# Attention stage: the rows of ones by transfer, the loads of K, Q and V spread between the rows of maxima

**Profiler page.** One profiled execution on the slowest core, in us unless ns is written; L12 is line 12 of the kernel. 1 busy time (PEld: TensorE's weight loads), 2 busy tenths in 40 slices (PEclk: granted clock), 3 DMA queues, 4 the chain that ended last, 5 costly groups with the idle time before them and its releaser, 6 DMA issues. The chain is left out here.

```text
span 2740.2 us, 37674 instructions
## 1 busy us (share of the span) xinstructions
PE 2396.3 (87%) x13418; PEld 1032.8 (38%) x13418; DVE 1976.9 (72%) x4137; ACT 1440.3 (53%) x2836; POOL 385.9 (14%) x439
## 2 busy tenths in 40 slices
PE   5745699999999999999999999983889897766798
PEld 3422233333333343333333333322444444544455
DVE  3315599999988888998889888502555555999676
ACT  1322356666777777777777777770112113544454
POOL 3241000000000001100000000010111111343342
PEclk9876799999999999999999999995999998888799
DMA  3543200000300000400000000002011000000001
GB/s 97 183 161 96 87 11 20 4 8 11 87 11 11 11 11 30 112 15 11 11 11 11 5 5 5 5 12 89 27 29 40 25 21 1 1 1 1 1 24 39
DMA packets 93530, 91.70 MB, mean 33 GB/s; under 512 B 10400, under 2 KB 80816, under 8 KB 93360
## 3 DMA queue, kind: packets, MB, share of 16 engines
q1 hardware_dynamic: 93360, 89.48, 10.6%
HBM read 55.37 MB, written 33.82 MB: 33 GB/s over the span
## 5 line engine op out<-in xcount | busy, mean ns | idle before, releaser
L718 DVE TENSOR_REDUCE mx<-ps 128x1 f32<-128x512 f32 (+3 forms) x2304 | 1307.0, 638 | 230.7 <-PE ps L651 131.4
L700 ACT ACTIVATE pb<-ps 128x512 f32<-128x512 f32 (+3 forms) x2304 | 1087.3, 589 | 552.2 <-PE ps L669 550.3
L669 PE MATMUL ps<-qb,kb 98*128 98x512 bf16 (+3 forms) x2304 | 803.9, 367 | 48.4 <-DMA qb<-cr 36.0
L648 PE MATMUL ps<-kb,qb 96*128 96x512 bf16 (+3 forms) x2304 | 791.4, 369 | 49.3 <-POOL kb L739 39.7
L684 PE MATMUL ps<-pb,vb 128*32 128x512 f32 (+2 forms) x4608 | 516.3, 566 | 1.1 <-POOL pb L745 1.1
L669 PEld LDWEIGHTS ps<-qb,kb 98*128 98x128 bf16 x2304 | 218.0, 97 | 437.2 <-ACT pb L700 225.5
L648 PEld LDWEIGHTS ps<-kb,qb 96*128 96x128 bf16 x2304 | 220.4, 98 | 388.2 <-DVE mx L718 215.0
L745 POOL TENSOR_SCALAR_AFFINE_SELECT pb<-pb 128x512 f32<-128x512 f32 x128 | 81.3, 635 | 1551.0 <-ACT pb L700 1550.8
L875 PE MATMUL ps<-w_e,xt_c 128*128 128x512 f32 x512 | 239.8, 617 | 21.9 <-ACT xt_c L989 21.9
L684 PEld LDWEIGHTS ps<-pb,vb 128*32 128x32 f32 x4608 | 120.7, 109 | 232.3 <-issue 133.2
L1348 DVE SCALAR_TENSOR_TENSOR w_inv<-col_inv,sc_inv,w_inv 128x64 f32<-128x64 f32 x512 | 152.7, 371 | 2.3
(11 more groups left out here) (253 smaller groups left out, 1894.4 us busy)
## 6 DMA issues: line engine op xcount, KB each, us to landing
kb<-k_parts SPq DMA_DIRECT2D x192, 64.0 KB, 2.7
qb<-q_parts SPq DMA_DIRECT2D x192, 64.0 KB, 2.4
v_ones<-v_a SPq DMA_DIRECT2D x8, 1024.0 KB, 6.5
vb<-v_ones SPq DMA_DIRECT2D x32, 256.0 KB, 3.3
attn_sums<-ob SPq DMA_DIRECT2D x32, 256.0 KB, 2.1
q_parts<-part SPq DMA_DIRECT2D x24, 256.0 KB, 2.6
k_parts<-part SPq DMA_DIRECT2D x24, 256.0 KB, 4.6
x_a<-in_L_attn_x SPq DMA_DIRECT2D x8, 512.0 KB, 4.4
```

Source lines behind the costliest of these rows:

```text
L648: mm = pe.matmul(ps[:, bank, 0:wide], qb[0:KROWS, n % QSLOTS, j, s * P:(s + 1) * P], kb[g % 2][0:KROWS, j, b * T:b * T + wide], start=True ...
L669: pe.matmul(ps[:, u % SSLOTS, o:T], kb[g % 2][0:SROWS, j, c * P:(c + 1) * P], qb[0:SROWS, n % QSLOTS, j, o:T], start=True, stop=True).then ...
L700: act.activation(pb[:, q % PSLOTS, j, o:T], ps[:, u % SSLOTS, o:T], ACT.Exp).then_inc(sem["probs"], 1)
L718: dve.tensor_reduce(mx[:, n % 2, j, s, b:b + 1], ps[:, bank, 0:wide], AX, ALU.max).then_inc(sem["max_used"], 1)
```

**Timings so far.**

| what | value |
|---|---|
| median of 3 runs | 2743.26 us (2740.97 to 2751.27) |
| the profiled execution | 2742.2 us, span 2740.2 us |
| busy over the span | PE 2396.3 us (87%), DVE 1976.9 (72%), ACT 1440.3 (53%), POOL 385.9 (14%) |
| 188.6 to 216.2 us | PE 0.00 us busy, DVE 0.00 |
| 230 to 242.3 us | PE 0.50 us busy, DVE 1.57 |
| 290 to 325 us | PE 10.40 us busy, DVE 9.51, granted clock 0.51 |
| 400 to 1750 us | PE 1344.82 us busy, DVE 1207.19, granted clock 1.00 |
| SyncE, loads of K and V of the second group | 56 transfers, issued from 287.19 us to 314.67 us |

**Computes.**

```python
x = L0_attn_x                                    # (1, 4096, 256)
x = x + _L0_attn_ref(_layernorm(x), Wq, Wk, Wv, Wout)   # causal softmax attention, 16 heads of 16
x = x + _L0_ffn_ref(_layernorm(x), ...)          # 8 experts, top 2
x = x + _L1_attn_ref(_layernorm(x), ...)         # landmark attention with a solve
x = x + _L1_ffn_ref(_layernorm(x), weight)

def _L0_attn_ref(x, Wq, Wk, Wv, Wout):
    q, k, v = (einsum('bld,dhe->blhe', x, W) for W in (Wq, Wk, Wv))
    a = einsum('bqhd,bkhd->bhqk', q, k) / Dh ** 0.5
    a = where(tril(ones), a, NEG_INF)
    o = einsum('bqhk,bkhd->bqhd', softmax(a), v)
    return einsum('blhe,hed->bld', o, Wout)
```

**Change tried.** The two rows of ones of each K buffer are now copied by four transfers (one a head) from a small tile `onesb`, which GpSimd sets. TensorE waits for them at the first score of the first and of the second group, and not ahead of its first product. Of the first group, only tiles 0, 1 and 2 are loaded ahead of the order; tile `n + 3` is loaded after the rows of maxima of tile `n` are sent. The loads of K and V of a later group are spread over the stores of five tiles (two tiles of keys after each of the first three, one after each of the last two).

```diff
--- before.py
+++ after.py
@@ -536,7 +536,7 @@
 def attend(nc, io, k, ps, scr):
     names = [f"k_in{i}" for i in range(NT)] + [f"v_in{i}" for i in range(NT)] + [f"q_in{i}" for i in range(QSLOTS)] + \
             [f"rows_in{i}" for i in range(QSLOTS)] + [f"stored{i}" for i in range(OSLOTS)] + \
-            ["scores", "probs", "cut", "summed", "max_ps", "max_used", "neg_max", "turned", "out_sb", "dve", "ones"]
+            ["scores", "probs", "cut", "summed", "max_ps", "max_used", "neg_max", "turned", "out_sb", "dve", "ones", "ones_b"]
     order = attend_order()
     ring = [st for st in order if st[0] in "mt"]
     ring_no = {u: i for i, u in enumerate(ring)}
@@ -558,6 +558,7 @@
         cb = sb("cb", [P, 2, SUB, G, 2], BF16)
         cr = sb("cr", [2 * G, 2, T], BF16)
         ob = sb("ob", [P, OSLOTS, T])
+        onesb = sb("onesb", [SROWS - KROWS, T], BF16)
 
         def uses(n, slots):
 
@@ -579,6 +580,11 @@
                         sp.dma_start(qb[r * DH:(r + 1) * DH, n % QSLOTS],
                                      qv[a, n // NT][:, :, ORDER[n] * T:(ORDER[n] + 1) * T]).then_inc(q_in[n % QSLOTS], 16)
 
+                def load_ones(p):
+                    for j in range(G):
+                        sp.dma_start(kb[p][KROWS:SROWS, j, :].rearrange("r (i n) -> r i n", n=T),
+                                     bc(onesb[:, :], 1, [SROWS - KROWS, NT, T])).then_inc(sem["ones"], 16)
+
                 def load_k(g, i):
                     if g:
                         sp.wait_ge(k_in[i], 96 * g)
@@ -600,22 +606,33 @@
                     for j in range(G):
                         sp.dma_start(qb[KROWS:SROWS, n % QSLOTS, j], cr[2 * j:2 * j + 2, n % 2]).then_inc(rows_in[n % QSLOTS], 16)
 
-                for i in range(NT):
+                def load_tile(i):
                     load_k(0, i)
                     load_q(i)
                     load_v(0, i)
+
+                load_tile(0)
+                load_tile(1)
+                sp.wait_ge(sem["ones_b"], 1)
+                load_ones(0)
+                load_tile(2)
                 for st in order:
                     n = st[1]
                     if st[0] == "t":
                         send_rows(n)
+                        if n + 3 < NT:
+                            load_tile(n + 3)
                     elif st[0] == "s" and G * CHUNK_NO[st[1:3]] + st[3] == G * LAST_CHUNK[n] + G - 1 and n + QSLOTS < NTL:
                         load_q(n + QSLOTS)
                     elif st[0] == "a" and CHUNK_NO[st[1:]] == LAST_CHUNK[n]:
                         store(n)
-                        if n == 1 or n % NT == NT - 1 and n // NT + 2 < NG:
-                            for i in range(NT):
-                                load_k(1 if n == 1 else n // NT + 2, i)
-                                load_v(1 if n == 1 else n // NT + 2, i)
+                        if n == 3:
+                            load_ones(1)
+                        for g in range(1, NG):
+                            m = n - (1 if g == 1 else (g - 1) * NT - 1)
+                            for i in ((0, 1), (2, 3), (4, 5), (6,), (7,))[m] if 0 <= m < 5 else ():
+                                load_k(g, i)
+                                load_v(g, i)
                 for n in range(NTL - OSLOTS, NTL):
                     sp.wait_ge(stored[n % OSLOTS], 16 * uses(n, OSLOTS))
 
@@ -634,7 +651,6 @@
                         pe.wait_ge(k_in[i], 96 * (g + 1))
                         seen_k.add((g, i))
 
-                pe.wait_ge(sem["ones"], 2)
                 for st in order:
                     n = st[1]
                     t, g = ORDER[n], n // NT
@@ -663,6 +679,8 @@
                         o = query_offset(n, c)
                         if c == 0 and j == 0:
                             pe.wait_ge(rows_in[n % QSLOTS], 64 * uses(n, QSLOTS))
+                            if n in (0, NT):
+                                pe.wait_ge(sem["ones"], 16 * G * (n // NT + 1))
                         keys_here(g, c // SUB)
                         if u >= SSLOTS:
                             pe.wait_ge(sem["probs"], u - SSLOTS + 1)
@@ -735,9 +753,8 @@
 
             @block.gpsimd
             def _(pool):
-                for p in range(2):
-                    pool.memset(kb[p][KROWS:SROWS, :, :], 1.0).then_inc(sem["ones"], 1)
-                    pool.wait_ge(sem["ones"], p + 1)
+                pool.memset(onesb[:, :], 1.0).then_inc(sem["ones_b"], 1)
+                pool.wait_ge(sem["ones_b"], 1)
                 for i, q in enumerate(CUT):
                     n, c = CHUNKS[q]
                     pool.wait_ge(sem["probs"], G * (q + 1))
```

**After the run.** Change in run time: -1.6%.

The changed kernel took 2701.3 us, median of 4 runs (2696.92 to 2701.73), beside 2743.16 us for the kernel before on the same chip: a ratio of 0.984, 95% interval 0.9821 to 0.9859. (The two medians alone give 0.985.) The profiled execution has a span of 2699.2 us, against 2740.2 before.

What follows compares the result with a forecast made beforehand. Waits held the kernel where the change acts, with TensorE the bound once the attention stage runs. 19 + 9 + 21 - 3 + 2 = 48 us, so 2743 - 48 = 2695 us, range 2683 to 2711.

Steps and rivals of the forecast that it cites:

- The bound: Attention stage: TensorE, 1344.8 us busy of the 1350 from 400 to 1750, sets the pace; time gained at the start reaches the end.
- The start of the maxima: Stage start: TensorE needs only K and Q of tile 0, not both memsets; maxima start near 197 us, 19 us gained.
- The two waits for rows: TensorE's waits for maxima rows: fewer loads ahead on SyncE gain about 9 us at rows 0 and 21 at rows 2.
- The new wait at tile 3: 14 loads after tile 2's store, ahead of the next rows: rows go some 6 us later, 3 us of new stall charged.
- The clock: TensorE: fewer idle stretches give back perhaps 2 us of low clock.
- The other outcome that was considered: Early tiles: loads delay score blocks, VectorE paces, gains absorbed, about 2750 us; no own chance (within 0.5% 0.03, slower 0.02).

**Why the prediction was right, and where its terms were off.**

The forecast was 2695 us, in a range from 2683 to 2711; 2701.3 were measured. The interval of the ratio allows a gain of 39 to 49 us, so the times alone do not tell the 48 us that were forecast from the 42 of the medians. The terms are judged by one profiled execution of each kernel.

**The main cause.** SyncE issues its transfers one after the other, and TensorE can start no score of a tile before that tile's rows of maxima have passed through SyncE. Before the change two blocks of loads stood ahead of such rows, eight tiles of K, Q and V and then 56 loads of the second group, and TensorE stood still for 11.8 and 24.2 us; the changed kernel has 2.8 and 3.4 us there. The third stall was the wait for two memsets of 13.75 us each. With the ones by transfer alone the kernel took 2746.2 us against 2741.7, no gain; with the spread loads alone 2715.8; with both 2701.3 against 2743.2. With both parts but the first group's tiles all loaded ahead it took 2730.1 us. So the freed queue is the main cause: at the end of the stage's last product it is worth 26.7 us by itself, and it is the condition for the 20 us of the memsets.

**The bound.** The forecast held that TensorE sets the pace once the stage runs, so that time gained at its start reaches the end. That held: 41.5 us ahead at the first score of tile 3 and 41.5 us ahead at the end of the stage's last product, nearly 1,490 us later.

**The start of the maxima**, forecast 19 us earlier: right in the stage's own time, 27.6 us from its first transfer before and 7.7 after. But the profiled run of the changed kernel entered the stage at 190.56 us, not 188.59; the stage ahead has the same program, and in the six profiles of this study its end lies between 187.92 and 190.56 us. 2.0 us of the miss lie there.

**The two waits for rows**, forecast to shrink by 9 and by 21 us: they shrank by 9.0 (11.8 to 2.8) and by 20.8 (24.2 to 3.4). What stands ahead of them was counted in transfers, and that count carried over. The page "DMA: Bandwidth & Descriptors" of the Trainium skill, section "Anatomy of one DMA — SWDGE (gpsimd) path", says that a wait on a semaphore happens on the issuing sequencer and not in the DMA engines. That section is about transfers issued by GpSimd; for SyncE's the trace agrees: SyncE waits for a cast before it issues anything later, and it issued tile 3's rows 6.2 us after their cast, with nothing but its own 14 loads between.

**The new wait at tile 3**, charged with 3 us: this term was too small. The delay of the rows was seen rightly (6 us forecast, 6.2 measured), but only half of it was charged as a stall, and no reason was given for the other half. TensorE's order leaves nothing to do there: it waited 5.9 us. With the loads moved behind the rows the kernel took 2688.1 us, 0.9808 of the time before, and this wait and that at tile 2 were gone. So the price was the whole delay, not half of it.

**The clock**, credited with 2 us: this term was wrong. From the first product of the stage to the same later product, near 405.8 us before and 364.5 after, TensorE was busy for 144.2 and 144.3 us. These are the stretches, before and then after, with columns of duration, busy time and count of PE, PEld, DVE, ACT and POOL, granted clock, DMA share and GB/s:

```profile
216.20:405.80 189.60, 144.20 (x801) 53.18 (x802) 137.70 (x260) 73.75 (x161) 9.53 (x15) 0.80 0.20 60
```

```profile
198.20:364.50 166.30, 144.33 (x797) 52.93 (x801) 137.62 (x260) 74.07 (x161) 9.53 (x15) 0.85 0.23 68
```

The mean clock rose from 0.80 to 0.85 only because idle time, which was at the low clock, dropped out; the products together ran no faster. The forecast tied the low clock to the idle stretches that go. In the records it had come before them: before the change it was already down to 0.50 from 292 to 294 us, ahead of the 24.2 us wait, and at tile 3, where there was no such wait, 0.53 from 358.7 to 366.0 us.

**The sum.** From the stage's first transfer: 19.9 + 9.0 + 20.8 - 5.9 = 43.8 us. Less 2.0 for the later entry, 0.4 over the rest of the stage and 0.5 in the stages behind it, this is about the 41.0 us between the two spans. 48 were forecast: of the 7 missing the new wait has 2.9, the clock 2.0, the entry 2.0 and the small losses later 0.9, against 0.7 that the first three waits gave beyond their forecast. The other outcome that was considered, about 2750 us with waits only changing places, did not come: of the bursts after tiles 1 to 5 just those ahead of the rows of tiles 2 and 3 cost time.

Small things stay open. The kernel with the rows first gained 14.3 us in its span over the changed kernel: 9.3 from the two waits, 2.6 from an earlier entry into the stage, and 1.4 near the stage's end, where 16 products of the sums took 1.71 us instead of 2.88: around them the granted clock was 1.00 (1735.5 to 1740.0 us) and not 0.76 (1748.6 to 1754.2 us of the changed kernel). Why the clock differed there is not known, and about 1 us more is made up of small steps. And a wait of about 2.7 us at tile 0 remained in both, where the rows stand behind the ones and the third tile of loads. With the spread loads alone, which have no transfers of the ones and a later start of the maxima, these rows left right behind their cast and the wait was 0.2 us; moving them ahead in the changed kernel was not tried.

**What to carry to other kernels.**

Where one engine issues both bulk loads and a small transfer that a compute engine is about to need, count the transfers ahead of the small one: here each load of K, Q or V cost SyncE about 0.47 us (13 in 6.2 us), those of 64 KB and those of 256 KB alike, and once TensorE's fixed order had nothing else, each became idle time of the whole stage. Put the small, urgent transfer first and the loads behind it: here, moving the loads behind the rows took out waits of 3.4 and 5.9 us. And judge two waits that follow each other together: taking the first away alone was worth nothing (2746.2 against 2741.7 us), because the second lasted until a moment that the first did not set. The opening page of the Trainium skill, "Trainium Kernel Development and Optimization", section "Key Constraints", says that issuing from several engines only saves the issuing sequencer's time; that was the scarce thing here, but no run here shows such a kernel.

**What the runs showed of the hardware that was not expected.**

At tiles 2 and 3 TensorE's clock fell ahead of the waits for rows, not because of them. These are stretches around the first score of tile 3 (columns as above). The changed kernel, whose 5.9 us wait begins at 313.0 us:

```profile
307.00:311.70 4.70, 3.25 (x19) 0.92 (x11) 4.66 (x9) 0.60 (x1) 0.00 (x0) 0.91 0.52 154
311.70:313.00 1.30, 1.30 (x3) 0.21 (x2) 1.30 (x4) 0.00 (x0) 0.00 (x0) 0.50 0.64 151
313.00:318.90 5.90, 0.03 (x2) 0.01 (x1) 1.75 (x3) 0.00 (x0) 0.00 (x0) 0.50 0.60 170
318.90:326.00 7.10, 7.10 (x26) 3.12 (x27) 3.77 (x9) 5.60 (x10) 0.00 (x0) 0.60 0.53 147
```

The kernel before, which has no wait for rows there:

```profile
354.00:358.70 4.70, 2.97 (x22) 1.02 (x18) 4.66 (x9) 0.60 (x1) 0.24 (x1) 1.00 0.43 140
358.70:366.00 7.30, 7.22 (x22) 2.79 (x23) 6.21 (x13) 4.25 (x8) 0.00 (x0) 0.53 0.02 4
```

And the kernel with the loads behind the rows, which has none either:

```profile
300.50:304.00 3.50, 2.35 (x17) 0.93 (x17) 3.46 (x7) 0.60 (x1) 0.00 (x0) 0.92 0.67 179
304.00:310.00 6.00, 6.00 (x13) 1.69 (x13) 5.73 (x10) 2.28 (x5) 0.00 (x0) 0.50 0.29 80
```

In all three, TensorE was busy for about two thirds of the first stretch, held up by VectorE, and then the clock is at the low one of its two levels, 1.2 GHz (0.50), whether a wait for rows follows or not. About 7 us of products around the first scores ran mostly at that level: 0.53 to 0.60 at tile 3 here, and 0.53 and 0.59 at tile 2 after waits of 24.2 and 3.4 us. Shortening or removing the waits gave back their own length and next to nothing of the clock's price, which agrees with the equal busy times of 144.2 and 144.3 us. Which part of the stretch ahead brought the clock down was not tried.

Filling two partitions with 16384 bf16 values each took GpSimd 13.75 us, in the kernel before as in the one with the spread loads alone, although it is only 64 KB; the memset of 512 values a partition in the changed kernel took 0.51 us.
